# An expert stage's gate and up products with weights as the stationary operand, and its table reads spread over the loop

### What does this kernel compute?

```python
def _L1_ffn_ref(hidden_states, gate_kernel, gate_proj, up_proj, down_proj):
    TOP_K = 8
    NUM_EXPERTS = 32
    B, S, D = hidden_states.shape
    T = B * S
    x2d = hidden_states.reshape(T, D)
    router_logits = x2d @ gate_kernel
    routing_weights = jax.nn.softmax(router_logits, axis=-1)
    routing_weights, selected_experts = jax.lax.top_k(routing_weights, TOP_K)
    routing_weights = routing_weights / jnp.sum(routing_weights, axis=-1, keepdims=True)
    ...
    w0 = jax.lax.ragged_dot(sorted_inputs, gate_proj, group_sizes, preferred_element_type=jnp.float32)
    w1 = jax.lax.ragged_dot(sorted_inputs, up_proj, group_sizes, preferred_element_type=jnp.float32)
    inter = jax.nn.silu(w0) * w1
    expert_out = jax.lax.ragged_dot(inter, down_proj, group_sizes, preferred_element_type=jnp.float32)
    ...
    output = jnp.einsum('BKE,BK->BE', per_token.astype(jnp.float32), routing_weights.astype(jnp.float32))
    return output.reshape(B, S, D)

x = x + _L0_xattn_ref(_layernorm(x), ctx_2048, ...)
x = x + _L0_ffn_ref(_layernorm(x), ...)
x = x + _L1_xattn_ref(_layernorm(x), ctx_2048, mask_BxS2_bk0)
x = x + _L1_ffn_ref(_layernorm(x), L1_ffn_gate_kernel, L1_ffn_gate_proj, L1_ffn_up_proj, L1_ffn_down_proj)
return x
```

### What was edited?

Gate and up of a tile are now formed transposed: for each of three groups of 128 weight columns and each of 4 chunks, 128x128 weights are held and the 128 rows of the tile stream through, so the hidden values come out with the hidden index on partitions. The weight columns are put in the order up 0-127, gate 0-127, then up 128-191 beside gate 128-191 in one group. The two hidden transposes are left out; ScalarE and VectorE split the hidden values out of SBUF, and they do this for tile t+1 in the same step as its SiLU. VectorE writes the hidden values in three products instead of two (the 64 last hidden rows twice, for the stacked half of the down weights). TensorE and ScalarE read their table entries in halves of a turn, at places between tiles, and none where the loop branches; VectorE reads its own behind the first split of the turn. The weight operands' addresses are now a fixed part plus one register for a whole tile.

```diff
@@ -46,6 +46,7 @@
 U = 8
 LEAD = 6
 V = U
+H = U // 2
 LOOPS = NTILE // U
 REST = NTILE - LOOPS * U
 NEWTON = 13
@@ -94,6 +95,11 @@
     regs = [eng.alloc_register(f"{name}{i}") for i in range(table.shape[-1])]
     eng.reg_load(regs, table)
     return [eng.snap(x, donate=True, min_val=least, max_val=most) for x in regs]
+
+
+def values(eng, regs, least, most):
+
+    return [eng.snap(x, min_val=least, max_val=most) for x in regs]
 
...
@@ -249,8 +255,8 @@
         xh = [f16(BIG, o + i * D // 2, (KC, P)) for i in range(2)]
         xl = [f16(BIG, o + D + i * D // 2, (KC, P)) for i in range(2)]
         o += 2 * D
-        eg = [BIG[:, o + i * M:o + (i + 1) * M] for i in range(2)]
-        o += 2 * M
+        eg = [BIG[:, o + i * 2 * P:o + (i + 1) * 2 * P] for i in range(2)]
+        o += 4 * P
         ea = [BIG[:, o + i * 2 * P:o + (i + 1) * 2 * P] for i in range(2)]
         o += 4 * P
         eah = [f16(BIG, o + i * P, (2 * P,)) for i in range(2)]
...
@@ -778,14 +784,16 @@
 
             def tile_silu(t, p):
                 act.wait_ge(s_ug, t + 1)
-                act.activation(eg[p], PS[:, 2 + p, 0:M], ACT.Silu, scale=1.0 / (H_S * E_S)).then_inc(s_es, 1)
+                act.activation(eg[p], PS[:, 2 + p, P:3 * P], ACT.Silu, scale=1.0 / (H_S * E_S)).then_inc(s_es, 1)
 
             def hidden_hi(t, p):
-                act.wait_ge(s_at, t + 1)
-                act.activation(eah[p], PS[:, 4, 0:2 * P], ACT.Copy).then_inc(s_ah2, 1)
+                act.wait_ge(s_ea, t + 1)
+                act.activation(eah[p], ea[p], ACT.Copy).then_inc(s_ah2, 1)
+
+            ROW_MOST = NE * CAP + (SPARES - 1) * P
 
             def rows_at(name, t, count):
-                return load_ints(act, name, TAB[0:1, 3, bass.ds(t, count)], 0, NE * CAP + (SPARES - 1) * P)
+                return load_ints(act, name, TAB[0:1, 3, bass.ds(t, count)], 0, ROW_MOST)
 
...
@@ -806,26 +814,42 @@
                 load_tile(t, 0, rows[t], due[t])
             tile_hi(0, 0, due[0])
             tile_hi(1, 1, due[1])
+            row_regs = [act.alloc_register(f"turn_row{i}") for i in range(H)]
+            due_regs = [act.alloc_register(f"turn_due{i}") for i in range(U)]
+            act.reg_load(row_regs, TAB[0:1, 3, LEAD:LEAD + H])
+            act.reg_load(due_regs, TAB[0:1, 1, 2:2 + U])
             tile_silu(0, 0)
+            hidden_hi(0, 0)
             with act.Fori(0, LOOPS) as it:
-                rows, due = rows_at("tile_row", it * U + 4, U + 4), experts_due("tile_due", it * U, U + 8)
                 for u in range(U):
                     t = it * U + u
 
-                    hidden_hi(t, u % 2)
-                    tile_hi(t + 2, u % 2, due[u + 2])
-                    load_tile((u + LEAD) % U, t + (V + LEAD - U + 1), rows[u + LEAD - 4], due[u + LEAD])
+                    if u == 0:
+                        rows, due = values(act, row_regs, 0, ROW_MOST), values(act, due_regs, 16, 16 * NE)
+                    elif u == H:
+                        rows, due = later_rows, later_due
+                    tile_hi(t + 2, u % 2, due[u % H])
+                    load_tile((u + LEAD) % U, t + (V + LEAD - U + 1), rows[u % H], due[u % H + LEAD - 2])
+                    if u == H - 2:
+                        later_rows = rows_at("later_row", it * U + (H + LEAD), H)
+                    elif u == H - 1:
+                        later_due = experts_due("later_due", it * U + (H + 2), U)
+                    elif u == U - 2:
+                        act.reg_load(row_regs, TAB[0:1, 3, bass.ds(it * U + (U + LEAD), H)])
+                    elif u == U - 1:
+                        act.reg_load(due_regs, TAB[0:1, 1, bass.ds(it * U + (U + 2), U)])
                     tile_silu(t + 1, (u + 1) % 2)
+                    hidden_hi(t + 1, (u + 1) % 2)
             t = LOOPS * U
-            rows, due = rows_at("last_row", t + LEAD, REST - LEAD), experts_due("last_due", t + 2, REST - 2)
+            rows, due = values(act, row_regs, 0, ROW_MOST), values(act, due_regs, 16, 16 * NE)
             for u in range(REST):
-                hidden_hi(t + u, u % 2)
                 if u + 2 < REST:
...
@@ -1375,13 +1399,16 @@
 
             def hidden_lo(t, p):
                 dve.wait_ge(s_ah2, t + 1)
-                v.tensor_tensor(eal[p], PS[:, 4, 0:2 * P], eah[p], ALU.subtract).then_inc(s_al2, 1)
+                v.tensor_tensor(eal[p], ea[p], eah[p], ALU.subtract).then_inc(s_al2, 1)
 
             def hidden(t, p):
                 dve.wait_ge(s_es, t + 1)
-                v.scalar_tensor_tensor(ea[p][:, 0:M], PS[:, 2 + p, M:2 * M], 1.0 / (H_S * E_S), eg[p], ALU.mult, ALU.mult)
-                v.scalar_tensor_tensor(ea[p][:, M:2 * P], PS[:, 2 + p, M + P:2 * M], 1.0 / (H_S * E_S), eg[p][:, P:M],
-                                       ALU.mult, ALU.mult).then_inc(s_ea, 1)
+                up, gate, scale = PS[:, 2 + p, :], eg[p], 1.0 / (H_S * E_S)
+                v.scalar_tensor_tensor(ea[p][:, 0:P], up[:, 0:P], scale, gate[:, 0:P], ALU.mult, ALU.mult)
+                for half in (slice(0, ML), slice(ML, P)):
+                    last = v.scalar_tensor_tensor(ea[p][half, P:2 * P], up[0:ML, 2 * P:3 * P], scale, gate[ML:P, P:2 * P],
+                                                  ALU.mult, ALU.mult)
+                last.then_inc(s_ea, 1)
 
...
@@ -1393,22 +1420,25 @@
             tile_lo(0, 0)
             tile_lo(1, 1)
             hidden(0, 0)
+            hidden_lo(0, 0)
             with dve.Fori(0, LOOPS) as it:
-                experts = load_ints(dve, "tile_expert", TAB[0:1, 0, bass.ds(it * U, U)], 0, NE - 1)
                 for u in range(U):
                     t = it * U + u
-                    hidden_lo(t, u % 2)
                     tile_lo(t + 2, u % 2)
+                    if u == 0:
+                        experts = load_ints(dve, "tile_expert", TAB[0:1, 0, bass.ds(it * U, U)], 0, NE - 1)
                     hidden(t + 1, (u + 1) % 2)
+                    hidden_lo(t + 1, (u + 1) % 2)
                     weigh(t, u, it * (U // V) + u // V, experts[u])
...
@@ -1705,23 +1735,30 @@
 
                 return load_ints(pe, name, TAB[0:1, 2, bass.ds(t, count)], 0, (WP - 1) * E16)
 
+            at_regs = [pe.alloc_register(f"turn_weights{i}") for i in range(H)]
+
+            def next_weights(t):
+                pe.reg_load(at_regs, TAB[0:1, 2, bass.ds(t, H)])
+
+            def first_weights(count):
+                return values(pe, at_regs[:count], 0, (WP - 1) * E16)
+
+            def held(first, count, at):
+                return we[:, first:first + (WP - 1) * E16 + count][:, bass.ds(at, count)]
+
             def tile_up(t, p, at):
-                for k in range(KC):
-                    hi = we[:, bass.ds(at + k * GU, GU)]
-                    lo = we[:, bass.ds(at + (EW + k * GU), GU)]
-                    last = three(PS[:, 2 + p, 0:GU], xh[p][:, k, :], xl[p][:, k, :], hi, lo, k == 0, k == KC - 1)
+                pe.wait_ge(s_xl, t + 1)
+                for g in range(GU // P):
+                    for k in range(KC):
+                        hi, lo = held(k * GU + g * P, P, at), held(EW + k * GU + g * P, P, at)
+                        last = three(PS[:, 2 + p, g * P:(g + 1) * P], hi, lo, xh[p][:, k, :], xl[p][:, k, :], k == 0, k == KC - 1)
                 last.then_inc(s_ug, 1)
-
-            def hidden_transpose(p):
-                nc.tensor.transpose(PS[:, 4, 0:P], ea[p][:, 0:P], ident[:, :])
-                nc.tensor.transpose(PS[:, 4, P:2 * P], ea[p][:, P:2 * P], ident[:, :]).then_inc(s_at, 1)
 
             def tile_down(t, p, at):
                 pe.wait_ge(s_al2, t + 1)
                 bank = PS[:, 5 + p, :]
                 w0h, w1 = KC * GU, KC * GU + D
-                hi, lo = we[:, bass.ds(at + w0h, D)], we[:, bass.ds(at + (EW + w0h), D)]
-                stack = we[:, bass.ds(at + w1, D)]
+                hi, lo, stack = (held(first, D, at) for first in (w0h, EW + w0h, w1))
                 three(bank, eah[p][:, 0:P], eal[p][:, 0:P], hi, lo, True, False)
...
@@ -1729,29 +1766,31 @@
 
             tile_transpose(0, 0, 0)
             tile_transpose(1, 1, 0)
-            pe.wait_ge(s_xl, 1)
-            tile_up(0, 0, weights_at("first_weights", 0, 4)[0])
+            pe.reg_load(at_regs, TAB[0:1, 2, 0:H])
+            tile_up(0, 0, first_weights(1)[0])
             with pe.Fori(0, LOOPS) as it:
-                at = weights_at("tile_weights", it * U, U + 4)
+                at = first_weights(H)
                 for u in range(U):
                     t = it * U + u
                     tile_transpose(t + 2, (u + 2) % U, it + (u + 2) // U)
 
-
-                    pe.wait_ge(s_ea, t + 1)
-                    hidden_transpose(u % 2)
                     tile_up(t + 1, (u + 1) % 2, at[u + 1])
                     tile_down(t, u % 2, at[u])
-            at = weights_at("last_weights", LOOPS * U, REST)
+                    if u == 1:
+                        at += weights_at("later_weights", it * U + H, H)
```

(25 more changed lines are left out.)

### What did one profiled run look like?

The page is one execution under the profiler, slowest core; times in us unless marked ns, Lnnn a source line. Parts: engine busy times, 40 slices in busy tenths (PEclk is TensorE's granted clock), DMA queues, the critical chain, the costliest instruction groups (busy, mean ns, idle before and its releaser), DMA issues.

```text
span 1520.2 us, 26971 instructions
## 1 busy us (share of the span) xinstructions
PE 1397.6 (92%) x7525; PEld 757.6 (50%) x7526; DVE 1026.8 (68%) x2471; ACT 505.1 (33%) x916; POOL 382.9 (25%) x313
## 2 busy tenths in 40 slices
PE   4599999999999999988989729999999999999997
PEld 3234444444444444444444315666666666666664
DVE  6848866985896546577776645666666666666664
ACT  1335444435334343332222103333333333333332
POOL 1000000000000000014546452344443334444443
PEclk9789999999999999999999959999999999999999
DMA  9955676767666678717665757889999989999886
GB/s 369 395 188 179 229 252 225 232 206 240 205 225 218 225 257 279 274 59 274 222 219 205 288 223 195 215 223 240 250 246 230 230 219 225 254 227 225 158 160 91
DMA packets 132696, 345.04 MB, mean 227 GB/s; under 512 B 15008, under 2 KB 19616, under 8 KB 125728
## 3 DMA queue, kind: packets, MB, share of 16 engines
q1 hardware_dynamic: 74528, 208.82, 40.8%
q0 software_dynamic: 34640, 85.74, 24.7%
q10 hardware_dynamic: 23472, 49.79, 10.3%
HBM read 192.68 MB, written 151.62 MB: 226 GB/s over the span
## 4 chain that ended last, share of the span: by engine, by line
PE 69%; DVE 12%; DMA 6%; issue 5%; another core or an unknown queue 3%; ACT 2%; SPq 2%; ACTq 1%; DVEq 0%; POOLq 0%
PE PS L1471 18%; PE PS L1473 18%; PE PS L1472 17%; PE PS L1701 4%; PE PS L1728 2%; PE PS L1727 2%; DMA split_experts<-HT 2%; DMA CST<-in_kv 2%; PE PS L1716 1%; PE PS L1717 1%; DMA BIG<-in_wdT 1%; PE PS L1429 1%; ACTq L95 1%; PE PS L1432 1%
## 5 line engine op out<-in xcount | busy, mean ns | idle before, releaser
L568 POOL DMA_INDIRECT out<-BIG,EX x159 | 247.1, 1554 | 360.9 <-DVE BIG L1391 185.2
L1471 PE MATMUL PS<-BIG 128*128 x795 | 268.3, 338 | 4.8 <-DVE BIG L1378 3.1
L1472 PE MATMUL PS<-BIG 128*128 x795 | 268.2, 337 | 0.0
L1473 PE MATMUL PS<-BIG 128*128 x795 | 268.2, 337 | 0.0
L1471 PE MATMUL PS<-HT,BIG 128*128 128x512 f16 (+1 forms) x512 | 196.6, 384 | 4.2 <-ACT EX L621 2.3
L1472 PE MATMUL PS<-HT,BIG 128*128 128x512 f16 (+1 forms) x512 | 196.1, 383 | 0.0
L1473 PE MATMUL PS<-HT,BIG 128*128 128x512 f16 (+1 forms) x512 | 196.0, 383 | 0.0
L546 POOL DMA_INDIRECT rows_by_expert<-HT,POS x128 | 124.3, 971 | 142.9 <-DVE POS L1276 108.4
L1471 PE MATMUL PS<-BIG,EX 128*128 128x512 f16 (+1 forms) x384 | 146.3, 381 | 6.6 <-DVE EX L1218 5.0
L1472 PE MATMUL PS<-BIG,EX 128*128 128x512 f16 (+1 forms) x384 | 146.2, 381 | 0.0
L1473 PE MATMUL PS<-BIG,EX 128*128 128x512 f16 (+1 forms) x384 | 146.0, 380 | 0.0
(11 more groups left out here) (239 smaller groups left out, 2240.5 us busy)
## 6 DMA issues: line engine op xcount, KB each, us to landing
BIG<-rows_by_expert ACTq DMA_DIRECT2D x159, 280.0 KB
HT<-in_experts SPq DMA_DIRECT2D x64, 640.0 KB, 4.8
BIG<-split_experts SPq DMA_DIRECT2D x32, 1152.0 KB
split_experts<-HT SPq DMA_DIRECT2D x96, 320.0 KB, 2.4
CST<-in_kv SPq DMA_DIRECT2D x64, 256.0 KB, 4.7
split_context<-RT SPq DMA_DIRECT2D x64, 256.0 KB, 4.5
BIG<-split_context SPq DMA_DIRECT2D x8, 2048.0 KB, 15.0
rows_by_expert<-X SPq DMA_DIRECT2D x32, 280.0 KB
```

The source lines that it names most:

```text
L568: pool.indirect_dma_start(a_out, bass.IndirectOffsetOnAxis(ap=IDY[:, u % V:u % V + 1], axis=0), yt[u % V], None, compute_op=ALU.add).then_ ...
L1471: mm(out, lh, rh, start=first, stop=False)
L1472: mm(out, lh, rl, start=False, stop=False)
L1473: return mm(out, ll, rh, start=False, stop=last_group)
```

### How long did it take before?

| | |
|---|---|
| median of 3 runs | 1517.9 us (1516.97 to 1525.52) |
| profiled execution, its own time | 1522.04 us |
| its span, instructions | 1520.2 us, 26971 |
| PE busy | 1397.6 us (92%), 7525 matmuls |
| PEld busy | 757.6 us (50%) |
| DVE busy | 1026.8 us (68%) |
| ACT busy | 505.1 us (33%) |
| POOL busy | 382.9 us (25%) |
| mean granted TensorE clock | 0.965 of full speed |
| DMA over the span | 345.04 MB, 227 GB/s mean |

### Did it help?

Slower: a run takes 1.9% more time than it did.

The change makes the kernel slower: 1551.37 us median (1546.11 to 1551.89, 4 runs) against 1520.83 us (1516.97 to 1525.52, 4 runs). The ratio is 1.0192, 95% interval 1.0151 to 1.0233.

A forecast was written before the change was run, and what follows sets the result against it. TensorE was taken to pace the expert stage: 0.15 to 0.22 us less a tile over 159 tiles gives 24 to 35 us, plus 6 us for reads, some taken back; 1518 less 27 is 1491 us, range 1475 to 1525.

The forecast's parts named there:

- Products and loads: Expert-stage gate/up: 36 products of 128 columns hide their loads, 0.054 to 0.056 us each, 1.95 to 2.02 us a tile.
- two transposes less: Expert stage, TensorE: leaving out the two hidden transposes saves 0.22 us a tile.
- the strongest way to the other side: Short products every 0.067 us, gate/up 2.4 us, each tile 0.23 more, kernel 1555 us; slower by over 1% had 0.16.
- The table reads: Loop turns: ScalarE idles 3.42 us at one, but most of 20 cost TensorE little; 6 us counted for the handful.
- The hidden chain: ScalarE and VectorE under the next tile's gate/up: about 3.4 us a tile for VectorE, close to the new pace.
- The scatter-adds: Expert stage: each expert's adds wait for the last one's to land and come near their limit; no separate size given.

### Why was the prediction wrong?

**The direction.** Forecast were 1491 us and, with a chance of 0.74, faster by over 1%; measured were 1551.37 against 1520.83 us, slower by 1.9%. The main cause: TensorE's sequencer. With the weights held in pieces of 128 columns it makes 27 addresses a tile from a register instead of 11, one every 0.124 us, 27 x 0.124 = 3.35 us; with its longer steps it took 3.58 and 3.51 us for two tiles from 1113.37 us on, all that the products need (3.53). So it has no time to spare, and whatever else it does or waits for comes on top: the table reads cost 0.54 and 0.66 us a turn, the branch 0.82 us, some 2.0 us in each of 19 turns or 38 us. A fourth tile of each turn loses 0.55 us, 10 to 11 us in all, where the sequencer waits for the split of the rows. With 12 addresses more, and nothing else changed in the number and size of products and loads, the kernel took 1775.78 us, 0.128 us for each. With the high weight parts held again in place of the low ones, which halves the gate/up addresses, the median tile took 3.526 us, and those with reads and branch no more than 3.57. With fixed weight addresses the median tile took 3.526 us too, and with scatter-adds of 64 columns instead of 512 beside them all stretches of 8 tiles behind the first took 28.21 us, reads and branches included.

**Products and loads: right.** The prediction held that a load of 128x128 hides under a stream of 128 columns, 0.054 to 0.056 us a product, and a tile of 3.46 to 3.53 us. With fixed addresses it is 0.056 us and 3.526 us, and in the undisturbed half of the changed kernel's tiles 0.056 and 3.53. The Trainium skill, TensorE: Matmul & The Clock Gate, section Back-to-back issue gap, gives about 81 ns for such pairs in a real kernel, and about 56 ns for the isolated step. Here 36 pairs in a row, tile after tile, go at 0.056 us when their addresses are fixed; the measurement decides. The changed kernel's mean is 2.36 / 36 = 0.066 us; only its slowest regular tiles, those at the branch, come to 2.83 / 36 = 0.079 us, close to 81 ns, and the runs show that this comes from the sequencer.

**Addresses: the step that failed.** The sum of the forecast (36 short products for 12 long ones, two transposes less, 6 us for the reads) had no term for them; in its place 27 operations of 0.124 us filled the sequencer, and the mean tile took 3.91 us instead of 3.46 to 3.53. Register-held addresses stood only in the strongest way to the other side: short products that don't hide their loads or addresses go every 0.067 us, a tile 0.23 us more, 1555 us. That time was nearly met, and so was the mean product, 0.066 us, but by luck: half of the tiles went at 0.056, the loads were hidden, and the loss came in the tiles in which the sequencer had something else to do or to wait for. The records of the trace before had the price: register operations 0.124 us apart, 11 a tile, with the sequencer idle between.

**The table reads: wrong sign.** Forecast was a gain of 6 us for the turns where ScalarE idled. The reads alone, put into the kernel before, cost 18 us: 1539.19 against 1521.29, since in the old order a read ahead of SiLU holds up the hidden transposes. In the changed order ScalarE has a tile's time for the hidden values, but TensorE's own reads fall on its full sequencer. ScalarE's reads reach it too, in one tile of each turn: at 1118.94 us of the changed kernel one took 2.01 us, SiLU and the splits of the rows came late behind it, and at 1123.9 us TensorE's sequencer stood 0.67 us at the wait for VectorE's split. The reads also got longer by being cut up: ScalarE's take 6.3 us a turn in the mean, four of them, where the two before took 2.1; why is not shown. The new products with the reads left at the head of a turn were not run, so the 31 us of the whole change are not split between its two parts.

**The hidden chain: right.** It was put at about 3.4 us a tile for VectorE and close to the pace; with stretches of 28.21 us for 8 tiles it doesn't hold TensorE up at 3.53. Only with ScalarE's reads in it, and a full sequencer behind it, does it cost the tile of 4.08 us.

**The scatter-adds: right place, too small.** They were named as near their limit, within "some gain". In the changed kernel they don't bind: its VectorE never waits for one. With fixed addresses they took most of the gain: 1535.19 us with full adds, 1487.69 us with adds of 64 columns. So with full adds the 1491 us of the forecast were not reached even with fixed addresses; one of four runs with half of the gate/up addresses came to 1500.95 us. It was not tried whether the kernel before gains from smaller adds.

**What stays open.** From the first to the last input transposes the stage of the changed kernel takes 614.5 us, and 556 us with fixed addresses and smaller adds. Of these 58.5 us, TensorE's reads and branches are 38 and the waits behind ScalarE's reads 10 to 11; the rest, some 10 us, was not split up. Open too are why one run with half of the addresses escaped the scatter-adds, and whether these hold VectorE up by their landing or by the load on the DMA.

### To carry to other kernels

Cutting a product into smaller ones multiplies the addresses, and where these come from a register each new one is an instruction in the same queue: count them against the tile's time (here 27 x 0.124 us against 3.53), since the busy columns don't show them. With slack the sequencer hid table reads and branches here (3.53 us for every tile with fixed addresses and small adds); once it was full, each of them was paid (4.07 to 4.35 us). Before taking microseconds from the leading engine, see what the next chain (here the scatter-adds, each expert behind the last) takes for the same tiles, and when moving work to "between" tiles, see whose chain waits behind it there.

### What did the runs show of the hardware?

- TensorE's register operation for a new weight address: 0.046 us in the records, but one every 0.124 us, with one or with two products between; 0.128 us each by the dose of 12.
- A load of 128x128 float16 and a product of 128 columns: 0.056 us a pair, in stretches of 36, at a granted clock of 1.00.
- Work issued ahead covers a slower sequencer for a while: in the tile of 1078.57 us nine products came at 0.056 us before the pace fell to that of the addresses; in undisturbed tiles the lead lasted for all 36.
- A read of 8 table entries into registers of ScalarE took 1.96 to 1.99 us in the median of the changed kernel, one of 4 entries 0.95 to 0.99; before, one of 12 took 0.79 and one of 16 took 1.03.
